# A five-layer graph network on one core: one-hots by pairs of tiles, and every second position with its low products first

## The diff under test

In layers two to five the one-hots of a group are built by the layout that layer one uses: two tiles are innermost, so that a tile's one-hot is read with a stride of two elements. In every second position the low products of the count matrix come first, then the group's low ones, its high ones, and the dense high ones.

```diff
-                def unit(u):
+                def hot_two(u, g, k):
                     reach(dve, S["summed"], u - 1)
-                    near_two = of_group(near, UNITS[u][1]).rearrange("p (h o j) -> p h o j", o=1, j=2)
-                    dve.tensor_tensor(onehot_two[:, u % 2, :, :, :],
+                    near_two = of_group(near, g).rearrange("p (h o j) -> p h o j", o=1, j=2)
+                    dve.tensor_tensor(onehot_two[:, k, :, :, :],
                                       count_two[:, :, :].unsqueeze(1).to_broadcast((P, TILES // 2, WINDOW, 2)),
                                       near_two.to_broadcast((P, TILES // 2, WINDOW, 2)),
                                       ALU.is_equal).then_inc(S["onehot_ready"], 1)
+
+                def unit(u):
+                    hot_two(u, UNITS[u][1], u % 2)
...
-                            hot_group(S["summed"], EVEN.first(layer) + i, SCATTERED + i, i % 2)
+                            hot_two(EVEN.first(layer) + i, SCATTERED + i, i % 2)
...
                 def position(layer, q):
 
-                    chunk_ready(layer, q)
-                    for i in range(CHUNK):
-                        chunk_high(layer, q, i)
-                    if q in later_plan.group_of:
+                    def group_ready():
                         g = later_plan.group_of[q]
                         k = g % 2
                         pe.wait_ge(S["onehot_ready"], EVEN.first(layer) + g + 1)
                         reach(pe, S["added"], EVEN.adds(layer) + max(2 * g - 2, 0))
                         pe.wait_ge(landed[k], (layer * LOOSE // 2 + g // 2 + 1) * TILES * 16)
-                        high_sums(window[k], k, onehot[:, k, :, :], k)
-                    chunk_low(layer, q)
-                    if q in later_plan.group_of:
-                        low_sums(window[k], k, onehot[:, k, :, :], k).then_inc(S["summed"], 1)
+                        return window[k], k, onehot_of(k), k
+
+                    chunk_ready(layer, q)
+                    if q % 2 == 0:
+                        for i in range(CHUNK):
+                            chunk_high(layer, q, i)
+                        if q in later_plan.group_of:
+                            group = group_ready()
+                            high_sums(*group)
+                        chunk_low(layer, q)
+                        if q in later_plan.group_of:
+                            low_sums(*group).then_inc(S["summed"], 1)
+                    else:
+                        chunk_low(layer, q, opening=True)
+                        if q in later_plan.group_of:
+                            group = group_ready()
+                            low_sums(*group, opening=True)
+                            high_sums(*group, opening=False).then_inc(S["summed"], 1)
+                        for i in range(CHUNK):
+                            chunk_high(layer, q, i, opening=False)
```

More of the change, by code:

```diff
@@ L1600, in edge_sums, with high_sums, low_sums @@
                 return ins
-            def high_sums(bank, k, hot, rows):
+            def high_sums(bank, k, hot, rows, opening=True):
                 for j in range(TILES):
-                    pe.matmul(bank[:, 0:WINDOW], row_parts[:, rows, j, 0:2 * D], tile_of(hot, j), start=j == 0, stop=False)
-            def low_sums(bank, k, hot, rows):
+                    ins = pe.matmul(bank[:, 0:WINDOW], row_parts[:, rows, j, 0:2 * D], tile_of(hot, j),
+                                    start=opening and j == 0, stop=not opening and j == TILES - 1)
+                return ins
+            def low_sums(bank, k, hot, rows, opening=False):
                 for j in range(TILES):
@@ L1609, in low_sums @@
                     ins = pe.matmul(bank[column, 0:WINDOW], row_parts[:, rows, j, 2 * D:3 * D], tile_of(hot, j),
-                                    start=False, stop=j >= TILES - 2)
+                                    start=opening and j < 2, stop=not opening and j >= TILES - 2)
                 return ins
@@ L1782, in sum_bin, with chunk_high @@
                               ring[:, slot, :], start=True, stop=True).then_inc(S["bin_done"], 1)
-                def chunk_high(layer, q, i):
+                def chunk_high(layer, q, i, opening=True):
                     batch, c = PLANS[layer].chunk_at[q]
                     slot = LOAD_SLOT[layer * POSITIONS + PLANS[layer].number[q]]
-                    first = q == PLANS[layer].opens[batch] and i == 0
-                    pe.matmul(dense_of(layer, batch), parts[:, c * CHUNK + i, 0:2 * D],
-                              counts_of(slot, i), start=first, stop=False)
+                    last = not opening and i == CHUNK - 1
+                    ins = pe.matmul(dense_of(layer, batch), parts[:, c * CHUNK + i, 0:2 * D], counts_of(slot, i),
+                                    start=opening and q == PLANS[layer].opens[batch] and i == 0,
+                                    stop=last and q == PLANS[layer].closes[batch])
+                    if last:
+                        ins.then_inc(S["counts_used"], 1)
                 def dense_of(layer, batch):
@@ L1811, in chunk_ready, with chunk_low @@
                         reach(pe, S["dense_added"], 2 * (D0 if layer == 0 else max(D0 - 1, DENSE)))
-                def chunk_low(layer, q, begin=0, end=CHUNK):
+                def chunk_low(layer, q, begin=0, end=CHUNK, opening=False):
                     plan = PLANS[layer]
@@ L1820, in chunk_low @@
                         ins = pe.matmul(dense_of(layer, batch)[column, :, :], parts[:, c * CHUNK + i, 2 * D:3 * D],
-                                        counts_of(slot, i), start=False,
-                                        stop=q == plan.closes[batch] and i >= CHUNK - 2)
-                    if end == CHUNK:
+                                        counts_of(slot, i), start=opening and q == plan.opens[batch] and i < 2,
+                                        stop=not opening and q == plan.closes[batch] and i >= CHUNK - 2)
+                    if end == CHUNK and not opening:
                         ins.then_inc(S["counts_used"], 1)
```

## What the kernel has to compute

```python
def conv(h, W, b):
    m = concatenate([h[dst], h[src], edge_attr], axis=1) @ W + b
    return segment_sum(m, dst, num_segments=n_nodes)
h = relu(conv(x, W1, b1)); h = relu(conv(h, W2, b2)); x = layernorm(x + conv(h, W3, b3))

def gcn(h, W, b):                       # src, dst with a loop at each node
    return segment_sum((h @ W)[src] * norm[:, None], dst, n) + b
x = layernorm(x + gcn(relu(gcn(x, G1, g1)), G2, g2))
```

## The kernel as it stood

| what | value |
|---|---|
| time, median of 3 | 4308.05 us |
| profiled execution: its time / its span | 4301.71 / 4299.9 us |
| mean granted TensorE clock | 0.982 |
| busy, share of the span: TensorE, GpSimd, VectorE, ScalarE | 94%, 64%, 49%, 28% |
| TensorE busy in 1700 to 2300 us, 2300 to 2900 us | 598.92 us, 590.58 us |
| TensorE busy in 2900 to 3600 us, 3600 to 4300 us | 680.58 us, 675.94 us |
| TensorE waits for gathered rows from 1600 us on | 39.8 us in 21 waits |
| TensorE waits for VectorE from 1600 us on | 8.5 us in 7 waits |

### Its profile

One profiled execution on the slowest core, in us unless ns is written; L12 is line 12 of the kernel. 1 busy time (PEld: TensorE's weight loads), 2 busy tenths in 40 slices (PEclk: granted clock), 3 DMA queues, 4 the chain that ended last, 5 costly groups with the idle time before them and its releaser, 6 DMA issues.

```text
span 4299.9 us, 78064 instructions
## 1 busy us (share of the span) xinstructions
PE 4051.5 (94%) x29419; PEld 2055.6 (48%) x29420; DVE 2109.7 (49%) x5385; ACT 1216.1 (28%) x1924; POOL 2758.5 (64%) x2739
## 2 busy tenths in 40 slices
PE   1499999999999999999999999999999999999999
PEld 0244444444444445555555555554555545545554
DVE  5588888888888412222214544543223322333333
ACT  1677777777777400000001111100000000000000
POOL 0376666666665147777737777763777774777775
PEclk7799999999999999999999999999999999999999
DMA  4466666666666787777797777778777779777775
GB/s 59 116 202 215 203 218 205 206 214 204 215 209 208 211 239 214 217 214 213 213 254 216 217 214 218 218 229 241 209 219 214 222 210 260 217 204 223 214 215 172
DMA packets 1001715, 901.04 MB, mean 210 GB/s; under 512 B 271634, under 2 KB 945498, under 8 KB 1001243
## 3 DMA queue, kind: packets, MB, share of 16 engines
q1 hardware_dynamic: 870586, 741.41, 57.2%
q0 software_dynamic: 74880, 115.33, 10.4%
q10 hardware_dynamic: 55874, 39.22, 3.2%
HBM read 742.60 MB, written 153.10 MB: 208 GB/s over the span
## 4 chain that ended last, share of the span: by engine, by line
PE 69%; POOL 12%; issue 6%; DVE 5%; DMA 4%; ACT 1%; SPq 1%; ACTq 0%; DVEq 0%; POOLq 0%
PE dense_sum L1789 18%; PE pair L1789 13%; POOL row_parts L695 11%; PE dense_sum L1820 11%; PE pair L1780 8%; PE pair L1820 7%; PE window L1598 2%; PE window L1604 2%; PE conv L1695 1%; DVE work L1478 1%; PE conv L1698 1%; DMA index_held<-in_src_dram 1%; DMA row_parts<-table_b,index_held 1%; PE pair L1604 1%; PE window L1609 1%
## 5 line engine op out<-in xcount | busy, mean ns | idle before, releaser
L1789 PE MATMUL dense_sum<-counts,parts 128*128 128x448 fp8e4 x5880 | 1378.5, 354 | 8.5 <-DMA counts<-matrix 6.0
L695 POOL DMA_INDIRECT row_parts<-table_a,index_held x928 | 966.2, 1041 | 487.5 <-issue 342.6
L695 POOL DMA_INDIRECT row_parts<-table_b,index_held x928 | 957.2, 1031 | 433.8 <-issue 380.3
L954 ACT CAST counts<-pair 128x784 fp8e4<-128x784 f32 x1120 | 883.6, 814 | 267.5 <-PE pair L1780 241.3
L1789 PEld LDWEIGHTS dense_sum<-counts,parts 128*128 128x128 bf16 x5880 | 555.5, 98 | 525.7 <-issue 78.8
L1789 PE MATMUL pair<-counts,parts 128*128 128x448 fp8e4 x3920 | 790.1, 353 | 0.0
L1478 DVE TENSOR_SCALAR work<-iota_x,work 128x392 bf16<-128x392 f16 x2240 | 644.0, 340 | 149.8 <-PE pair L1780 147.1
L1780 PE MATMUL pair<-work 128*128 128x392 bf16 x2240 | 655.0, 335 | 29.8 <-ACT counts L954 16.2
L1820 PE MATMUL dense_sum<-counts,parts 128*64 128x448 fp8e4 x5880 | 665.5, 359 | 0.0
L744 POOL DMA_INDIRECT row_parts<-table_x,index_held x464 | 531.1, 1145 | 126.8 <-issue 121.0
L1789 PEld LDWEIGHTS pair<-counts,parts 128*128 128x128 bf16 x3920 | 363.9, 98 | 385.2 <-issue 69.3
(11 more groups left out here) (203 smaller groups left out, 2737.4 us busy)
## 6 DMA issues: line engine op xcount, KB each, us to landing
counts<-matrix SPq DMA_DIRECT2D x700, 784.0 KB
matrix<-counts SPq DMA_DIRECT2D x140, 784.0 KB
row_parts<-table_a,index_held POOLq DMA_INDIRECT x928
row_parts<-table_b,index_held POOLq DMA_INDIRECT x928
work<-deg_dram ACTq DMA_DIRECT2D x56, 224.0 KB
work<-dinv_dram ACTq DMA_DIRECT2D x56, 224.0 KB
edge_in<-in_edge_attr_dram SPq DMA_DIRECT2D x195, 64.0 KB
table_a<-turned_parts SPq DMA_DIRECT2D x56, 168.0 KB
```

Of the source, the lines that this page charges most:

```text
L695: pool.indirect_dma_start(out=row_parts[:, k, j, :], out_offset=None, in_=tables[layer], in_offset=bass.IndirectOffsetOnAxis(ap=of_tile(j) ...
L954: act.copy(to[:, :, :, i, :], pair_bank[number % 2][:, :, 0:COLUMNS].rearrange("p i (b c) -> p i b c", c=SPAN), saturate=False).then_inc(S ...
L1789: pe.matmul(dense_of(layer, batch), parts[:, c * CHUNK + i, 0:2 * D], counts_of(slot, i), start=first, stop=False)
```

## Timing with the edit

The edit saved 1.6% of the run time.

The kernel takes 4240.58 us (median of 3 runs, 4239.86 to 4241.47) instead of 4308.05 us: the ratio is 0.9844, with a 95% interval of 0.9821 to 0.9866, about 67 us less.

A forecast was written before the change was run, and what follows sets the result against it. TensorE was taken to bound the kernel from layer two on; 32 us from the order and 2 us from one-hots, less perhaps a sixth and a few us for strided reads, gave about 30 us less: 4278 us, range 4258 to 4300.

The forecast's parts named there:

- The order: In layers two to five, reordered TensorE products let two positions share one pair of turns, saving 32 us.
- a turn from high to low products: On TensorE, going from products with weights over 128 columns to 64-column halves run two abreast costs 0.09 us.
- the turn back: On TensorE, going from products with 64-column halves to those with weights over 128 columns costs 0.11 us.
- 57% of the boundaries between two positions free of layer steps: Share of boundaries in layers two to five without convolution or transposes between low products; estimated from 6 of 14 in layer three.
- VectorE is half idle and TensorE waits for it only a few us; I count 2 us: One-hots by pairs save VectorE 123 us over 232 groups, but only 2 us of the kernel's time.
- The gathers swallow perhaps a sixth of the gain: Near the layers' starts the gathers set the pace, which takes away perhaps a sixth of the gain.
- The way to the other side: Odd positions request rows 1.2 us earlier; if gathers lag half a microsecond at 116 odd groups, 58 us more: 4334 us.
- Reading one-hots with a stride: In the group matmuls on TensorE, strided reading of one-hots may cost a few us.

## Afterwards

### Why the prediction was too small

The time fell, as forecast, but by 67 us where 30 us was forecast; 4240.58 us lies below the range. The main cause of what was missed: the shorter one-hots hold up fewer of GpSimd's gathers. They alone, with the order as before, brought the kernel from 4303.56 us (before, timed along with it) to 4266.97 us, 37 us less, where the forecast counted 2 us. The new order gave the other 30 us.

**The order was priced about rightly.** The forecast was 32 us, from 0.09 us for a turn from high to low products and 0.11 us for the turn back, with 57% of the boundaries between two positions free of layer steps. With the one-hots cut to 16 columns (the products then read old ones), so that TensorE hardly waits for rows, the kernel took 4246.61 us in the old order and 4215.53 us in the new one: 31 us. With one-hots by pairs on both sides the ratios to before, 0.9844 with the new order and 0.9913 without it, differ by some 30 us (26 us by the times themselves, which were not taken together). That 32 and 30 us lie so close holds some luck: between the two profiles with pairs TensorE's busy time fell by 38 us, and its idle time grew by 7 us. The Trainium skill says on the page "TensorEngine Tiling (Array Packing)", section "Key Properties", that a change of the tiling mode, other than of the tile within one, drains TensorE; the trace agrees in so far as eight low products hold TensorE for 0.33 us ahead of high ones and for 0.23 us ahead of low ones.

**The step that failed: "VectorE is half idle and TensorE waits for it only a few us; I count 2 us".** The forecast asked only whether TensorE waits for VectorE, and that part came out near the count: from 1600 us on these waits were 8.8 us before (the table of before leaves one of 0.3 us out) and 5.9 us with pairs alone. The way to TensorE goes through GpSimd: a gather that starts while a one-hot of 1.21 us is being built mostly takes far longer than usual. In the timeline of before two such gathers took 1.80 and 1.98 us, against a usual 0.944 us; of the 204 in layers two to five 185 took over 1.1 us, and most of these ended about 0.82 us after the one-hot did. As the one-hots went from 1.21 us to 0.68 us (pairs alone) and to about 0.15 us (16 columns), in the old order, the mean gather of layers two to five went from 1.036 to 0.986 and 0.954 us, TensorE's waits for rows from 39.8 to 13.8 and 3.5 us, and the time from 4303.56 to 4266.97 and 4246.61 us.

The Trainium skill says on the page "SBUF — State Buffer", section "Who interferes with whom", that a VectorE instruction with two inputs in SBUF contends with a GpSimd instruction that reads SBUF, through a shared read port; the long gathers agree with that, but no run here told this port from another one that the two might share. The same section of the Trainium skill has it that such an instruction did not stall DMAs in a probe, and infers that making descriptors needs the write port; here GpSimd's indirect DMAs were held up (mean 1.036 against 0.954 us), and the measurement decides.

**Why so little moved so much.** GpSimd issues a group's eight gathers one after the other, mostly 0.30 us apart and 0.33 us on average. By the means a group costs it about 8 x (1.036 + 0.33) = 10.9 us before and 8 x (0.986 + 0.33) = 10.5 us with pairs alone (estimates). TensorE's own pace is best seen with the one-hots cut to 16 columns and the old order, where it hardly waited: a group followed the last one (starts of the one-hots of the 7th and the 57th, divided by 50) after 11.0, 11.2, 10.6 and 10.5 us in layers two to five. So in layers four and five, which have fewer steps than layer three, GpSimd was slightly the slower one before, and with pairs alone the two are about level. The measured pace agrees: taken in the same way it was 11.0, 11.4, 11.0 and 10.9 us before, and 11.1, 11.4, 10.8 and 10.6 us with pairs alone. The lead of the kernel with pairs alone, that is how much earlier than before it reaches the same point, shows it too. Taken at the second addition of the first group and of the 57th in a layer, it stays near -3 us in layers two and three (-3.3 to -3.8, then -3.9 to -1.7; the lag is there when layer two begins), then grows from -1.7 to 16.4 us in layer four and from 16.4 to 29.6 us in layer five, mostly in single steps of up to 5 us. The lead of the new order, with the one-hots cut to 16 columns on both sides, grows in all four layers, from -2 to 30 us.

**"The gathers swallow perhaps a sixth of the gain": right or wrong by what the one-hots cost.** Against before it has the wrong sign, as TensorE's idle time fell by 23 us. For the order taken by itself, with pairs on both sides, a sixth is about what was given back (7 of 38 us of busy time). With the long one-hots the gathers swallow about two thirds: the new order alone took 4293.56 us, 10 us less than before, not 31, while the waits for rows grew from 39.8 to 64.4 us. Shorter one-hots make room for the order's gain, so the two together are worth more (1.56% of the time) than the two apart (0.87% and 0.21%).

**The way to the other side** was that odd positions ask for rows about 1.2 us earlier, and GpSimd can't keep up. It exists: with the long one-hots 47.6 of the 64.4 us of waits stand at the low products with which a group in an odd position begins. With one-hots by pairs the waits for rows end at 20.4 us, and it doesn't decide.

**Reading one-hots with a stride** was put at a few us. From 1600 us on the groups' high products kept TensorE busy for 143.2 us with pairs alone, for 140.6 us before and for 139.0 us with the old layout cut to 16 columns: 3 to 4 us, about as forecast (brief stretches at the lower clock may be a part of it).

### What to carry to other kernels

Price a VectorE operation also by what it does to GpSimd's operations beside it: look for instructions whose duration has a second value, and for what ran when they did. Compare the pace of every engine that feeds the bottleneck, gaps between its instructions included, with the bottleneck's own pace stage by stage; where they lie within a few per cent, a saving on either alone is partly given back, and two small savings are worth more together. Where TensorE alternates between full-width and half-width weights, let equal kinds meet across the border of two rounds.

### What the runs showed of the hardware

- A gather of 128 rows keeps GpSimd busy for 0.944 us (median after the change), and for 1.80 and 1.98 us in two cases beside a one-hot of 1.21 us; with the order as before, the count of gathers over 1.1 us beside a one-hot went from 207 to 137 as the one-hots shrank to 0.68 us, and to 4 as they shrank to about 0.15 us.
- A gather is held up by a one-hot that is already under way: before, 185 of the 204 gathers that started during one took over 1.1 us, but only 22 of the 153 during which one started.
- With the new order alone, a wait of 4.16 us for rows was followed by a stretch with a granted clock of 0.66, in which 28 products took 7.78 us instead of 5.47 us: a wait's price is not its length alone.
- The same comparison of 128 x 1024 elements took 1.21 us with float16 input and each tile's one-hot contiguous, and 0.68 us with bf16 inputs and pairs of tiles innermost; no run here told the type from the layout.
